# Batch 0's keys and queries stacked on chip, keys and values computed ahead of x, and maxima in eight consecutive beats

## Chip, cores and metric

The kernel runs on all 8 cores of one Trainium2 chip. The metric is device microseconds of the slowest core. The cores exchange nothing: each computes 256 of the 2,048 rows of the output, and all eight read the same kind of inputs at the same time.

## The reference, cut to what matters

Two layers of cross-attention and a mixture of experts on `x` (4 batches x 512 rows x 128), with a context of 4 x 154 x 96:

```python
x = x + xattn0(layernorm(x), ctx)   # 16 heads of 8, with biases
x = x + ffn0(layernorm(x))          # top-1 of 8 experts, capacity 256 rows each, first come first served
x = x + xattn1(layernorm(x), ctx)   # 8 heads of 64
x = x + ffn1(layernorm(x))          # shared expert + top-4 of 16, in groups
```

Only `ffn0` couples rows: whether a row still finds room with its expert depends on the choices of all rows before it. So each core computes layer 0's attention and the experts' logits for all four batches, and all the rest for its own 256 rows alone.

## The kernel before, in words

**The long stage.** Layer 0's attention over all batches is cut into 8 jobs (batch b = k // 2, half of the heads h = k % 2). A job has 10 score tiles (`TILES`), one per beat. In a beat TensorE multiplies one tile of scores (`score`, L679), ScalarE takes its exponential (`exp`, L451), and at fixed beats of each job TensorE multiplies exponentials with values (`unit`, L692). The softmax's maxima come ahead: eight times per job TensorE forms raw scores (`maximum`, L663) and VectorE reduces them (L1077); then `maxima_turn` (L711) transposes them, ScalarE writes them negated into `negm` (L474), and SyncE copies them by DMA into the rows of `qst` below the queries, from where the score matmul adds them. The job's first score waits for that copy (`a_ng_st`).

**The order is written by hand.** A loop over beats from `FIRST_BEAT` to `LAST_BEAT` stands in the program of each of TensorE, ScalarE and VectorE, and each step has its beat in a constant (`MAX_AT`, `MAX_TURN`, `VALUES_AT`, `TURN_LAST`, ...). Job k's beats are shifted by 10 k. Every engine takes its steps in this order and waits on semaphores. The maxima of job k stand at beats 10k-18 to 10k-9, so those of job 0, and six of job 1's, come before beat 0, the first score.

**What must be there first.** Keys and queries are split into a float16 part and its float16 remainder (`kp`, `qp`), and a stacked operand (`kst`, `qst`: for each head 24 rows high, low, high) holds what one matmul needs. The stacking moves rows between partitions, and it is done through DRAM: SyncE writes `kp` into `k_parts` (L279) and reads it back into `kst` (L301); for each batch it writes `qp` into `q_parts` (L285, three DMAs) and reads it back into `qst` (L292, two DMAs). 

**The front, engine by engine.** SyncE loads the context (all batches), batch 0 of x, the constants, the rest of x; ScalarE's queue loads `w_kv` and `w_first`. VectorE: statistics of batch 0 (L1031, L1034, L1036), low halves of the keys (L1058), `scaled` (L1043: subtract mean, multiply by `rstd`), then batches 1 to 3. GpSimd: zeroes `keys` (L348), raises the variance to the power -0.5 (L353), zeroes `v0` (L357), scales batch 3 (L364). TensorE: 6 fillers (`stay_awake`, L568: matmuls of zeros whose result nobody reads), keys (L575), 6 fillers, then for each of the batches 0, 1, 2: `turn_in` (transposes, L589), half of a batch's values (`values_in`, L603), 3 fillers, `queries` (L613). ScalarE copies each result out of PSUM (L403 keys, L411 transposed rows, L415 queries, L423 values), VectorE forms the remainder (`query_low`, L1048). Batch 3 is turned at beat -13, its queries stand at -10, values of batch 3 at beats 57 and 58.

**The tail.** After the last job's exponentials the core goes through its own rows: experts, layer 1's attention, layer 1's experts. The change leaves it alone.

Of the kernel before, what the change touches and what calls it, by code (L numbers as in the profile page):

```python
# [98 lines left out]
AWAKE = {"loads": 6, "rows": 6, "turned": 3, "first": 1, "rows1": 2, "raw": 1, "weighed": 1,  # L99
# [40 lines left out]
def build(nc, x, xT, ctxT, w_kv, w_first, w_kv1, w_late, be, cf, cb, kones, out):  # L140
    qd = nc.dram_tensor("q_parts", [B, NG0, GH, len(QPART), HD0, NQ], F16, kind="Internal").ap()
    kd = nc.dram_tensor("k_parts", [GH, len(KPART), HD0 * NG0, B * NK], F16, kind="Internal").ap()
    es = ExitStack()
    with es:
        def sb(name, shape, dt=F32):
# [37 lines left out]
        kp = sb("kp", [P, 2, B * NK], F16)  # L183
# [68 lines left out]
            "ld_ctx ld_x0 ld_x ld_xr ld_wkv ld_wf ld_wl ld_wkv1 ld_cf ld_cb ld_be "  # L252
# [18 lines left out]
        def _(sp):  # L271
            sp.dma_start(ctx, ctxT).then_inc(s["ld_ctx"], 16)
            sp.dma_start(xs[:, 0:QT, :], x[:, 0:QT, :]).then_inc(s["ld_x0"], 16)
            sp.dma_start(cfs[:], cf).then_inc(s["ld_cf"], 16)
            sp.dma_start(xs[:, QT:, :], x[:, QT:, :]).then_inc(s["ld_x"], 16)

            for t, part in enumerate(KPART):
                sp.wait_ge(s[("k0_hi", "k0_lo")[part]], 2)
                sp.dma_start(kd[:, t], kp[:, part, :]).then_inc(s["k_wr"], 16)  # L279

            def write_queries(b, part):
                sp.wait_ge(s[("q0_hi", "q0_lo")[part]], b + 1)
# [5 lines left out]
            def stack_queries(b):  # L288
                sp.wait_ge(s["q_wr"], 16 * len(QPART) * (b + 1))
# [10 lines left out]
            def stack_keys(a):  # L300
                sp.dma_start(kst[HR * a:HR * a + HR, :, a * NK:(a + 1) * NK],  # L301
                             kd[a].rearrange("t (d g) (b k) -> (t d) (g b) k", g=NG0, b=B)).then_inc(s["k_st"], 16)

            sp.wait_ge(s["kst_zero"], 1)
            sp.wait_ge(s["k_wr"], 16 * len(KPART))
            sp.dma_start(kst[KR:KM], kones.bitcast(F16).unsqueeze(1).broadcast_to([GH, B * NG0, CW]))\
                .then_inc(s["kones_st"], 16)
            stack_keys(0)
            stack_keys(1)
            write_queries(0, 0)  # L310
            write_queries(0, 1)
# [32 lines left out]
        def _(pool):  # L344
# [4 lines left out]
            pool.wait_ge(s["ld_cf"], 16)  # L349
# [30 lines left out]
            g.memset(s1[:].rearrange("p t (g c) -> p t g c", g=G1)[:, :, :, ROWS:], 0.0).then_inc(s["pads"], 1)  # L380
            pool.wait_ge(s["ld_xr"], 16)
# [1015 lines left out]
```

## Time and profile before

| | us |
|---|---|
| three timed runs, median (lowest to highest) | 172.2 (171.7 to 173.86) |
| the profiled execution, its own time | 171.49 |
| its span, first to last instruction of the slowest core (core 5) | 169.6 |
| spans of the eight cores | 165.1 to 169.6 |
| busy on core 5: TensorE / weight loads / VectorE / ScalarE / GpSimd | 148.2 / 82.8 / 104.3 / 78.5 / 30.6 |

Every row starts with the time since the core's first instruction, then how long the piece lasted. A row that merges several instructions ("x4") gives their joint length. A matmul of float32 appears as two records. In brackets stands how long the engine had been idle and what ended it. The times of the execution and of the span differ by 1.9 us, which is what lies around the first and the last instruction.

### The profile page before, as it was taken

To read this page: it belongs to the slowest core of one execution; us is meant where nothing else is said; L and a number is where in the kernel's file an instruction comes from. 1 tells how busy PE (TensorE), PEld (TensorE's weight loads), DVE (VectorE), ACT (ScalarE), POOL (GpSimd) and SP (SyncE) were. 2 spreads that over 40 slices of the span, in tenths; PEclk is the share of its full clock that TensorE was granted. 3 is DMA by queue.
4 is the path that set the end of the run, shared out by engine and by line. 5 is a ranking of instruction groups with operands and counts; after the bars stand their busy time and mean duration, and the time that the engine had idled before them with its cause. 6 is when DMAs were issued, how large, how long until landed. Compare 5 with 4: busy or idle time off the path is not lost.

```text
span 169.6 us, 2713 instructions; the slowest of 8 cores (165.1 to 169.6 us)
## 1 busy us (share of the span) xinstructions
PE 148.2 (87%) x956; PEld 82.8 (49%) x956; DVE 104.3 (61%) x296; ACT 78.5 (46%) x174; POOL 30.6 (18%) x35
## 2 busy tenths in 40 slices
PE   6374998796999998999979999899999969999883
PEld 1223575355533434343244463422477749967673
DVE  2059671596596868588785963264436867355860
ACT  3020023230286766666665747778312548315800
POOL 8326429800000075000100000000000300010500
PEclk9999999997599999999999999999999999999999
DMA  5872278403203950403113061000000000000001
GB/s 128 87 231 85 42 145 205 129 1 97 94 0 95 326 165 0 146 0 86 64 27 123 0 188 71 6 4 0 0 0 4 0 0 0 4 0 0 2 4 31
DMA packets 8189, 10.98 MB, mean 65 GB/s; under 512 B 2440, under 2 KB 6912, under 8 KB 8048
## 3 DMA queue, kind: packets, MB, share of 16 engines
q1 hardware_dynamic: 7904, 10.42, 22.5%
q10 hardware_dynamic: 272, 0.39, 0.8%
q8 instruction: 8, 0.13, 0.3%
q14 instruction: 5, 0.04, 0.1%
HBM read 8.56 MB, written 2.18 MB: 63 GB/s over the span
## 4 chain that ended last, share of the span: by engine, by line
PE 66%; DVE 18%; DMA 5%; ACT 4%; issue 3%; POOL 1%; SPq 0%; DVEq 0%; ACTq 0%; POOLq 0%
PE banks L692 13%; PE banks L679 10%; PE banks L663 8%; DVE mx L1077 6%; DMA xs<-x 5%; PE banks L603 5%; PE banks L568 4%; PE banks L613 3%; PE banks L910 3%; PE banks L977 2%; DVE xn L1043 2%; PE banks L848 2%; ACT pt L451 2%; PE banks L888 2%; PE banks L728 1%
## 5 line engine op out<-in xcount | busy, mean ns | idle before, releaser
L1077 DVE TENSOR_REDUCE mx<-banks 128x4 f32<-128x616 f32 x64 | 48.5, 795 | 19.0 <-PE banks L663 18.8
L451 ACT ACTIVATE pt<-banks 128x512 f32<-128x512 f32 x80 | 45.0, 593 | 20.0 <-PE banks L679 19.6
L679 PE MATMUL banks<-asked,keys 128*128 128x512 f16 x80 | 30.6, 390 | 0.8 <-ACT pt L451 0.6
L663 PE MATMUL banks<-keys,asked 128*128 128x308 f16 x128 | 28.3, 306 | 3.1 <-DVE mx L1077 3.1
L692 PE MATMUL banks<-pt,v 128*32 128x512 f32 x192 | 25.6, 605 | 0.0
L663 PEld LDWEIGHTS banks<-keys,asked 128*128 128x128 f16 x128 | 12.0, 104 | 14.5 <-DVE mx L1077 6.7
L568 PE MATMUL banks<-zeros 128*128 128x512 bf16 x44 | 17.1, 509 | 2.1 <-DVE zeros L1051 1.2
L679 PEld LDWEIGHTS banks<-asked,keys 128*128 128x128 f16 x80 | 8.1, 104 | 21.2 <-ACT pt L451 15.6
L385 POOL TENSOR_TENSOR rstd<-ve,consts_f 128x2 f32<-128x2 f32 x3 | 2.1, 709 | 82.9 <-DVE ve L1036 82.9
L603 PEld LDWEIGHTS banks<-wkv,ctx_wide 112*128 112x128 f32 x64 | 10.3, 240 | 1.6 <-issue 1.5
L603 PE MATMUL banks<-wkv,ctx_wide 112*128 112x36 f32 x64 | 10.1, 312 | 0.8 <-ACT v L423 0.8
L382 POOL TENSOR_SCALAR xr<-xr,w_first_s 128x2048 f32<-128x2048 f32 x1 | 5.4, 5447 | 27.2 <-DMA xr<-xT 27.2
L1031 DVE BATCH_NORM_STATS2 st<-xs 128x6 f32<-128x128 f32 x22 | 5.0, 279 | 7.8 <-DMA xs<-x 7.7
L568 PEld LDWEIGHTS banks<-zeros 128*128 128x128 bf16 x44 | 5.5, 135 | 7.3 <-issue 2.8
L480 ACT ACTIVATE oT<-banks 128x512 f32<-128x512 f32 x8 | 4.8, 598 | 8.1 <-PE banks L692 8.1
L1043 DVE TENSOR_SCALAR xn<-xs,mv,rstd 128x128 f32<-128x128 f32 x18 | 7.2, 585 | 1.3 <-POOL rstd L385 0.8
L415 ACT ACTIVATE qp<-banks,w_first_s 128x512 f16<-128x512 f32 x4 | 2.8, 688 | 11.3 <-PE banks L613 11.3
L411 ACT ACTIVATE lnT<-banks 128x512 f32<-128x512 f32 x4 | 2.4, 600 | 9.8 <-PE banks L589 9.8
L692 PEld LDWEIGHTS banks<-pt,v 128*32 128x32 f32 x192 | 3.8, 108 | 6.1 <-issue 3.2
L1177 DVE TENSOR_TENSOR mxr<-banks,lnT 128x256 f32<-128x256 f32 x8 | 3.3, 421 | 5.5 <-PE banks L747 5.3
L353 POOL TENSOR_TENSOR rstd<-ve,consts_f 128x4 f32<-128x4 f32 x4 | 4.1, 1024 | 12.6 <-DVE ve L1036 12.6
L613 PE MATMUL banks<-lnT,w_first_s 128*128 128x512 f32 x8 | 5.9, 826 | 0.0
(176 smaller groups left out, 206.8 us busy)
## 6 DMA issues: line engine op xcount, KB each, us to landing
w_late_s<-w_late SPq DMA_DIRECT2D x4, 596.0 KB, 4.2
q_parts<-qp SPq DMA_DIRECT2D x12, 128.0 KB, 2.4
asked<-q_parts SPq DMA_DIRECT2D x8, 192.0 KB, 3.4
xr<-xT SPq DMA_DIRECT2D x1, 1024.0 KB, 5.5
xs<-x SPq DMA_DIRECT2D x1, 768.0 KB, 9.6
consts_b<-const_b SPq DMA_DIRECT2D x1, 608.0 KB, 5.1
k_parts<-kp SPq DMA_DIRECT2D x3, 154.0 KB
keys<-k_parts SPq DMA_DIRECT2D x4, 115.5 KB
```

Source lines behind the costliest of these rows:

```text
L382: g.tensor_scalar(xr[:], xr[:], bo0c, None, ALU.add).then_inc(s["xr_bias"], 1)
L451: a.activation(pt0[:, t % PT, :], ps[SCORES[t % 2]], ACT.Exp, scale=SCALE0).then_inc(s["a_exp"], 1)
L568: mm(ps[bank], zeros[:, 0:P], zeros[:], start=True, stop=True)
L603: last = mm(ps[VALUES_BANK[b]][:, w * n:(w + 1) * n], ctx_wide[:, b, WINDOW_AT[w]:WINDOW_AT[w] + P], wv0[:, WINDOWS[w][1]], start=True, st ...
L613: mm(ps[(1, 5)[b % 2]][:], wq0, lnT0[:, b % 2, :], start=True, stop=True).then_inc(s["q0_ps"], 1)
L663: last = mm(ps[MAXIMA[t % 2] + r][:, 0:2 * NK], qst[:, b, g, i * P:(i + 1) * P], kst[:, B * g + b, r * 2 * NK:(r + 1) * 2 * NK], start=Tru ...
L679: mm(ps[SCORES[t % 2]], kst[:, B * g + b, j * P:(j + 1) * P], qst[:, b, g, :], start=True, stop=True).then_inc(s["a_s"], 1)
L692: last = mm(ps[VALUES][c:c + VW, :], v0[:, k // 2, 2 * (k % 2) + g, 2 * ENTRY[j, z]:2 * ENTRY[j, z] + 2] .rearrange("p a w -> p (a w)"), p ...
L910: last = mm(ps[g][:, f * (HD1 + 1):(f + w) * (HD1 + 1)].rearrange("p (w d) -> p w d", w=w), pt1[:, i, c * P:(c + 1) * P], v1[:, WINDOW[j]: ...
L1031: v.bn_stats(st[:, first + i, :], xs[:, first + i, :]).then_inc(s[f"ln_st{k}"], 1)
L1043: ts(dst, xs[:, t, :], mv[:, t, 0:1], rstd[:, t:t + 1], ALU.subtract, ALU.mult)\
L1077: v.reduce_max(mx[:, k % 2, :, m % 2, m // 2].rearrange("p (r a) -> p r a", r=2), banks[:, at:at + 2, 0:2 * NK].rearrange("p r (a k) -> p ...
```

## The change

- **Batch 0 on chip.** `w_kv` and `w_q` are copied so that each group of four heads has its columns three times in stacked order (`wk3` by VectorE, `wq3` by ScalarE). One matmul per group then gives the stacked rows at once in PSUM (96 rows). ScalarE writes the high part, multiplied by a 0/1 column (`lowk`, `lowq`), VectorE subtracts it, and the result is the stacked operand. For the keys VectorE then makes four masked copies (`kd_st`, 96 x 616 float16 each) into `kst`; the queries go straight into `qst`. Nothing of batch 0 goes through DRAM. Batches 1 to 3 keep that way, with keys of three batches.
- **Order of loads.** SyncE: context of batch 0, x of batch 0, context of batches 1 to 3, x of batches 1, 2, 3 one by one (each now contiguous in DRAM), rest of the constants, mask rows (`kones`). ScalarE's queue: `w_kv`, first part of the constants, first part of `w_first`, its rest.
- **Front on TensorE.** 8 fillers, stacked keys of batch 0, keys of the others, the values of batches 0 and 1 (all 32 matmul pairs' worth, four halves), 4 fillers once the variance is there, `turn_in(0)`, 2 fillers, four stacked query matmuls. Then the loop of beats.
- **Into the loop.** Batch 1 is turned at beat -12, its queries at -9; batch 2 at 5 and 7; batch 3 at 15 and 17. Statistics of batch 2 at beat -6, of batch 3 at 3. Values of batch 2 at -13 and -10, of batch 3 at -7 and -2. GpSimd scales batches 1, 2, 3 (before: 3 alone). `v0` is zeroed by VectorE.
- **Maxima** at 10k-15 to 10k-8, eight beats in a row, so five of job 1's come before beat 0.
- SyncE issues `load_queries(k + 1)` after job k's negated maxima for k = 0, 1, 2 (before: batch 1 ahead of all, batch 2 after job 0's, batch 3 after job 1's). Job 2's first maximum waits for `q_st2` and now for the stacked keys.

```diff
-MAX_AT = [-18, -17, -16, -14, -13, -12, -10, -9]
+MAX_AT = [-15, -14, -13, -12, -11, -10, -9, -8]
-VALUES_AT = {(2, 0): -8, (2, 1): -6, (3, 0): 57, (3, 1): 58}
-VALUES_IN = {2: -4, 3: 60}
-VALUES_BANK = (4, 4, 4, 0)
-TURN_LAST, QUERIES_LAST, LOW_LAST, ROUTER_IN, ROUTER_FOLD = -13, -10, -9, -5, -3
+VALUES_AT, VALUES_IN = {(2, 0): -13, (2, 1): -10, (3, 0): -7, (3, 1): -2}, {2: -9, 3: -1}
+STATS_AT = {-6: 2, 3: 3}
+TURN_AT, TURNED_AT = {-12: 1, 5: 2, 15: 3}, {-11: 1, 6: 2, 16: 3}
+QUERIES_AT, HIGH_AT, LOW_AT = {-9: 1, 7: 2, 17: 3}, {-8: 1, 8: 2, 18: 3}, {-7: 1, 9: 2, 19: 3}
+QUERIES_BANK = (None, 1, 0, 0)
+DIRECT_BANK = (1, 5, 4, 0)
+VALUES_BANK = (6, 7, 4, 5)
-AWAKE = {"loads": 6, "rows": 6, "turned": 3, "first": 1, ...
+AWAKE = {"loads": 8, "rows": 0, "scale": 4, "turned": 2, "first": 2, ...
...
# SyncE
-            sp.dma_start(ctx, ctxT).then_inc(s["ld_ctx"], 16)
-            sp.dma_start(xs[:, 0:QT, :], x[:, 0:QT, :]).then_inc(s["ld_x0"], 16)
-            sp.dma_start(cfs[:], cf).then_inc(s["ld_cf"], 16)
-            sp.dma_start(xs[:, QT:, :], x[:, QT:, :]).then_inc(s["ld_x"], 16)
+            sp.dma_start(ctx[:, 0:1, :], ctxT[:, 0:1, :]).then_inc(s["ld_c0"], 16)
+            sp.dma_start(xs[:, 0:QT, :], x[0].rearrange("p (t d) -> p t d", t=QT)).then_inc(s["ld_x0"], 16)
+            sp.dma_start(ctx[:, 1:, :], ctxT[:, 1:, :]).then_inc(s["ld_ctx"], 16)
+            for b in range(1, B):
+                sp.dma_start(xs[:, QT * b:QT * b + QT, :], x[b].rearrange("p (t d) -> p t d", t=QT))\
...
+            sp.dma_start(cfs[:, cf_first:], cf[:, cf_first:]).then_inc(s["ld_cf"], 16)
+            sp.wait_ge(s["kst_zero"], 1)
+            sp.dma_start(kst[KR:KM], kones...).then_inc(s["kones_st"], 16)
...
-            write_queries(0, 0)
-            write_queries(0, 1)
-            stack_queries(0)
-            load_queries(1)
...
-                if k == 0:
-                    load_queries(2)
+                if k < B - 1:
+                    load_queries(k + 1)
...
# TensorE
+            for g in range(NG0):
+                last = mm(ps[2 + g // 2][0:KR, g % 2 * NK:(g % 2 + 1) * NK], wk3[:, g * KR:(g + 1) * KR], ctx[:, 0, :],
+                          start=True, stop=True)
...
             pe.wait_ge(s["ld_ctx"], 16)
+            mm(ps[5][:, 0:(B - 1) * NK].rearrange("p (b k) -> p b k", b=B - 1), wkv[:, 0:D], ctx[:, 1:, :],
+               start=True, stop=True).then_inc(s["k0_ps"], 1)
...
+            for b in range(2):
+                for half in range(2):
+                    values_in(b, half)
+            stay_awake(0, AWAKE["rows"])
+            pe.wait_ge(s["ln_ve0"], 1)
+            stay_awake(0, AWAKE["scale"])
...
+            turn_in(0)
+            pe.wait_ge(s["k0_lo"], 1)
+            stay_awake(5, AWAKE["turned"])
+            pe.wait_ge(s["ln_T0"], 1)
+            for g in range(NG0):
+                mm(ps[DIRECT_BANK[g]][0:KR, :], wq3[:, g * KR:(g + 1) * KR], lnT0[:, 0, :], start=True, stop=True)\
+                    .then_inc(s["qd_ps"], 1)
...
# ScalarE
+            def direct_high(g):
+                act.wait_ge(s["qd_ps"], g + 1)
+                if g >= 2:
+                    act.wait_ge(s["qd_lo"], g - 1)
+                a.activation(qh[:, g % 2, :], ps[DIRECT_BANK[g]][0:KR, :], ACT.Identity, bias=bqm[0:KR, g:g + 1],
+                             scale=lowq[0:KR]).then_inc(s["qd_hi"], 1)
...
# VectorE
+            v.memset(v0[:].rearrange("p b g e w -> p (b g e w)").bitcast(U32), 0).then_inc(s["v0_zero"], 1)
+            dve.wait_ge(s["ld_wkv"], 16)
...
+                v.tensor_copy(wk3[:]..., wk...).then_inc(s["wk3"], 1)
...
+            for a in range(GH):
+                ts(kst[0:KR, 0:NG0, a * NK:(a + 1) * NK], kk[:], head[0:KR, a:a + 1], None, ALU.mult)\
+                    .then_inc(s["kd_st"], 1)
...
+            for g in range(NG0):
+                dve.wait_ge(s["qd_hi"], g + 1)
+                stt(qst[0:KR, 0, g, :], ps[DIRECT_BANK[g]][0:KR, :], bqg[0:KR, g:g + 1], qh[:, g % 2, :],
+                    ALU.add, ALU.subtract).then_inc(s["qd_lo"], 1)
```

## Rows read from the trace of the kernel before

**Rows 1.** The cores: span and mean granted clock.
```profile
core 0: 165.4 us, clock 0.979
...
core 5: 169.6 us, clock 0.980
```
**Rows 2.** The chain that ended last, core 5: start, length, what.
```profile
1.51 8.50 DMA xs<-x
```
**Rows 3.** Timeline of core 5: the loads' first users, VectorE beside GpSimd.
```profile
1.40 4.37 POOL L348 MEMSET keys<- 128x5120 uint32 x1
...
7.12 2.42 PE L575 MATMUL banks<-ctx_wide,wkv 112*128 112x308 f32 x4 [3.20 <-DMA ctx_wide<-ctxT]
...
10.04 0.87 DVE L1031 BATCH_NORM_STATS2 st<-xs 128x6 f32<-128x128 f32 x4 [7.73 <-DMA xs<-x]
...
12.64 2.66 POOL L357 MEMSET v<- 128x3072 f32 x1
12.72 3.22 DVE L1043 TENSOR_SCALAR xn<-xs,mv,rstd 128x128 f32<-128x128 f32 x4 [0.43 <-POOL rstd L353]
...
23.89 1.11 DVE L1043 TENSOR_SCALAR xn<-xs,mv,rstd 128x128 f32<-128x128 f32 x4
```
**Rows 4.** Timeline of core 5: the same matmuls early and late.
```profile
1.18 2.74 PE L568 MATMUL banks<-zeros 128*128 128x512 bf16 x6 [1.18 <-DVE zeros L1051]
...
15.43 1.11 PE L589 MATMUL banks<-consts_f,xn 128*128 128x128 f32 x4 [2.23 <-DVE xn L1043]
...
16.33 1.76 PE L603 MATMUL banks<-wkv,ctx_wide 112*128 112x36 f32 x8
...
19.17 1.91 PE L613 MATMUL banks<-lnT,w_first_s 128*128 128x512 f32 x2
...
29.26 1.02 PE L613 MATMUL banks<-lnT,w_first_s 128*128 128x512 f32 x2
...
30.12 0.98 PE L603 MATMUL banks<-wkv,ctx_wide 112*128 112x36 f32 x8
```
**Rows 5.** Timeline of core 5: copies between a matmul and its next user.
```profile
27.23 0.75 DVE L1048 SCALAR_TENSOR_TENSOR qp<-banks,w_first_s,qp 128x512 f16<-128x512 f32 x1 [2.23 <-ACT qp L415]
...
30.32 0.69 ACT L415 ACTIVATE qp<-banks,w_first_s 128x512 f16<-128x512 f32 x1 [2.27 <-PE banks L613]
```
**Rows 6.** Timeline of core 5: the first reductions, the first score.
```profile
31.47 5.03 DVE L1077 TENSOR_REDUCE mx<-banks 128x4 f32<-128x616 f32 x7 [3.48 <-PE banks L663]
...
45.45 0.63 PE L679 MATMUL banks<-asked,keys 128*128 128x512 f16 x1
```
**Rows 7.** Windows of core 5: busy PE, PEld, DVE, ACT, POOL, then granted clock, DMA.
```profile
38.00:40.00 2.00, 0.64 (x7) 0.35 (x4) 2.00 (x4) 0.27 (x1) 0.00 (x0) 1.00 0.03 10
...
44.00:46.00 2.00, 2.00 (x9) 0.96 (x8) 1.27 (x2) 0.18 (x1) 0.00 (x0) 0.50 0.58 192
```
**Rows 8.** Windows of core 5, as Rows 7: from first exponential to last.
```profile
46.00:120.20 74.20, 70.51 (x492) 28.48 (x494) 51.03 (x123) 51.16 (x106) 6.17 (x2) 0.99 0.24 74
```
**Rows 9.** Groups of the page: VectorE's reductions.
```profile
L1077 DVE TENSOR_REDUCE mx<-banks 128x4 f32<-128x616 f32 x64 | 48.5, 795 | 19.0 <-PE banks L663 18.8
```
**Rows 10.** Timeline of core 5: SyncE's queue after job 0's maxima.
```profile
38.60 0.71 SPq L324 DMA_DIRECT2D asked<-negm  x1
...
42.87 0.81 SPq L292 DMA_DIRECT2D asked<-q_parts  x2
```
**Rows 11.** DMA issues of the page: median us to landing.
```profile
asked<-q_parts SPq DMA_DIRECT2D x8, 192.0 KB, 3.4
```
**Rows 12.** Timeline of core 3: batch 0 of x has landed.
```profile
7.99 0.68 DVE L1031 BATCH_NORM_STATS2 st<-xs 128x6 f32<-128x128 f32 x3 [5.68 <-DMA xs<-x]
```
**Rows 13.** Line L679 on core 0, then on core 5: first to last start.
```profile
L679 PE MATMUL banks<-asked,keys x80: 376/379/390, 41.8 to 115.6; 128*128 128x512 f16 x80
...
L679 PE MATMUL banks<-asked,keys x80: 376/379/634, 45.5 to 119.8; 128*128 128x512 f16 x80
```
**Rows 14.** Timeline of core 0: its first half of values.
```profile
14.36 0.98 PE L603 MATMUL banks<-wkv,ctx_wide 112*128 112x36 f32 x8
```

More of the change, by code:

```diff
@@ L96 @@
 WL_PARTS = 4
-AWAKE = {"loads": 6, "rows": 6, "turned": 3, "first": 1, "rows1": 2, "raw": 1, "weighed": 1,
+AWAKE = {"loads": 8, "rows": 0, "scale": 4, "turned": 2, "first": 2, "rows1": 2, "raw": 1, "weighed": 1,
          "rows2": 8, "turned2": 3, "choice": 3}
@@ L169, in build @@
         wv1 = wkv1[:, H1 * HD1:].rearrange("c (g a d) -> c g a d", g=G1, a=GH)
+        bqg, bqm = (wf[:, wf_at[n]] for n in ("bqg", "bqm"))
+        wq3, wk3 = sb("wq3", [P, NG0 * KR]), sb("wk3", [CR, NG0 * KR])
         ident, center, minus_half, prior = (cfs[:, cf_at[n]] for n in ("ident", "center", "minus_half", "prior"))
+        lowq, lowk, head = (cfs[:, cf_at[n]] for n in ("lowq", "lowk", "head"))
+        cf_first, wf_first = cf_at["center"].start, wf_at["wo"].start
         identb, before, onesb = (cbs[:, cb_at[n]] for n in ("ident", "before", "ones"))
@@ L609, in queries @@
                 pe.wait_ge(s["ln_T0"], b + 1)
-                if b >= 2:
-                    pe.wait_ge(s["q0_hi"], b - 1)
-                    pe.wait_ge(s["q0_lo"], b - 1)
-                mm(ps[(1, 5)[b % 2]][:], wq0, lnT0[:, b % 2, :], start=True, stop=True).then_inc(s["q0_ps"], 1)
-            stay_awake(6, AWAKE["rows"])
-            for b in range(B - 1):
-                turn_in(b)
-                values_in(b // 2, b % 2)
-                stay_awake(6, AWAKE["turned"])
-                queries(b)
-            values_in(1, 1)
+                if b == 1:
+                    pe.wait_ge(s["qd_lo"], 1)
+                mm(ps[QUERIES_BANK[b]][:], wq0, lnT0[:, b % 2, :], start=True, stop=True).then_inc(s["q0_ps"], 1)
+            for b in range(2):
[4 more added lines that the diff above has]
+            stay_awake(0, AWAKE["scale"])
+            pe.wait_ge(s["ld_cf0"], 16)
+            pe.wait_ge(s["wq3"], len(QPART))
+            turn_in(0)
[5 more added lines that the diff above has]
+                    .then_inc(s["qd_ps"], 1)
             def keys1():
@@ L783, in _ @@
                         values_in(b, half)
-                if beat == TURN_LAST:
-                    turn_in(B - 1)
-                if beat == QUERIES_LAST:
-                    queries(B - 1)
-                if VALUES_AT[2, 1] < beat < 0:
-                    pe.wait_ge(s["q0_hi"], B)
-                    pe.wait_ge(s["q0_lo"], B)
-                    stay_awake(SCORES[1], AWAKE["first"])
+                if beat in TURN_AT:
+                    turn_in(TURN_AT[beat])
+                if beat in QUERIES_AT:
+                    pe.wait_ge(s["ld_wf"], 16)
+                    queries(QUERIES_AT[beat])
                 if beat == ROUTER_IN:
-                    pe.wait_ge(s["q0_hi"], B - 1)
-                    pe.wait_ge(s["q0_lo"], B - 1)
+                    pe.wait_ge(s["q0_lo"], 1)
+                    pe.wait_ge(s["ld_cf"], 16)
+                    pe.wait_ge(s["ld_wf"], 16)
                     mm(ps[1][:, 0:E0], center, wg, start=True, stop=True).then_inc(s["wgc_ps"], 1)
@@ L1297, in _constants @@
     cf[:, at["minus_half"]] = -0.5
+    for a in range(GH):
+        cf[HR * a:HR * (a + 1), at["head"].start + a] = 1
+        for t in range(len(QPART)):
+            rows = slice(HR * a + HD0 * t, HR * a + HD0 * (t + 1))
+            cf[rows, at["lowq"]] = QPART[t]
+            cf[rows, at["lowk"]] = KPART[t]
     order = _token_tiles(core)
@@ L1352, in ctx_rows @@
         return np.concatenate([v, np.zeros((CR - DC - 1, *v.shape[1:]), np.float32)], axis=0)
-    w_first = pack(W_FIRST, {"wq": a["L0_xattn_Wq"], "wo": a["L0_xattn_Wo"], "woT": a["L0_xattn_Wo"].T,
+    bqg = a["L0_xattn_bq"].reshape(NG0, GH, 1, HD0)
+    bqg = np.repeat(bqg, len(QPART), axis=2).transpose(1, 2, 3, 0)
+    bqm = np.zeros_like(bqg)
+    for t in range(len(QPART)):
+        if QPART[t]:
+            bqm[:, t] = bqg[:, t]
+    bqg, bqm = bqg.reshape(KR, NG0), bqm.reshape(KR, NG0)
+    below = np.zeros((P - KR, NG0), np.float32)
+    w_first = pack(W_FIRST, {"bqg": np.concatenate([bqg, below]), "bqm": np.concatenate([bqm, below]),
+                             "wq": a["L0_xattn_Wq"], "wo": a["L0_xattn_Wo"], "woT": a["L0_xattn_Wo"].T,
                              "wg": a["L0_ffn_wg"], "bq": a["L0_xattn_bq"][:, None], "bo": a["L0_xattn_bo"][:, None],
```

242 lines of the change are left out of this document (136 added, 106 removed).

## Prediction, made blind

> **What bounds the kernel now.** I read the cores first, then the chain of waits, then the timeline of the first 50 us, then windows. The execution is as long as its slowest core, core 5 with 169.6 us; core 0 needs 165.4 [rows 1]. The first and last start of the score matmul on both [rows 13] show where the 4.2 us lie: core 0 starts its scores at 41.8, core 5 at 45.5; first to last score takes 73.8 and 74.3, and from the last score to the end both need 49.8. So the kernel is a front up to the first score, a loop of 74 us and a tail of 50 us, and only the front differs from core to core.
>
> The front is a chain of latencies. On core 5 it begins with the load of x's first batch, which lands at 10.0 [rows 2]; then statistics, scaling, transposes, queries, their trip through DRAM, and the first reduction of maxima at 31.47; the first score comes 14.0 us later, at 45.45 [rows 6]. TensorE's speed matters in it. The same work has two lengths [rows 4]: half a batch of values 1.76 us at 16.3 and 0.98 at 30.1, one query matmul (two records) 1.91 at 19.2 and 1.02 at 29.3. These are the 1.2 and the 2.4 GHz level, though the granted clock isn't shown lowered so early. Later it is: from 44 to 46 it stands at 0.50, after a stretch (38 to 40) in which TensorE was busy 0.64 us of 2 [rows 7].
>
> The loop is TensorE's: 70.5 busy us of 74.2, VectorE and ScalarE 51 each [rows 8]. There, work added to TensorE costs its length; work on the other two costs only where TensorE waits for it.
>
> **The change, part by part.**
>
> (a) *Front up to the first reduction.* Batch 0's trip through DRAM goes (write, read back, today up to 7.7 us: 42.87 - 38.60 for the three writes, then 3.4 to land [rows 10, 11]). What is late next is TensorE, which now has to do the keys and two whole batches of values before it turns x. Its new order on core 5:
> - The other batches' context lands third in SyncE's queue, with the context of batch 0 and x of batch 0 ahead: 0.53 MB in all, the same bytes that today end with x's landing. That was 10.0 on core 5 and 7.99 on core 3 [rows 2, 12]. I take 10.0. The stacked keys of batch 0 (616 columns like today's keys, 2.42 us [rows 3]) fit ahead of it if `wk3` is ready by 7.5.
> - Key matmul, 462 of 616 columns: 1.8 (fast 0.9).
> - Four halves of values: 4 x 1.76 = 7.0 slow, 4 x 0.98 = 3.9 fast [rows 4]; I take 5.5, as the cores were at either level at this time.
> - Four fillers: six took 2.74 slow [rows 4], so 1.8 slow, 0.9 fast; taken 1.3. They start when the variance is there, which is earlier.
> - Transposes 1.11 slow, half of it fast; 0.9. Copy by ScalarE about 0.6 (its like, with bias, 0.69 [rows 5]).
> - Four stacked query matmuls of 512 columns: about 1.8 each slow and 0.9 fast; one slow and three fast, 4.5.
> - The last high part 0.69, its remainder 0.75 [rows 5], hand-overs 0.3: 1.7. VectorE makes all four remainders before its first reduction. First maxima matmul 0.3.
>
> Sum: 10.0 + 1.8 + 5.5 + 1.3 + 0.9 + 0.6 + 4.5 + 1.7 + 0.3 = 26.6, against 31.5: **-4.9**. All slow it is 10.0 + 1.8 + 7.0 + 1.8 + 1.1 + 0.6 + 7.2 + 1.7 + 0.3 = 31.5, no gain; all fast with the landing of core 3, 20.2.
>
> VectorE lies beside this. Its new pieces have no row: three copies for `wk3` and four masked copies of 616 float16. By elements, a float32 scaling of 128 takes 1.11 / 4 = 0.28 [rows 3], and a reduction of 616 from PSUM 0.795 [rows 9]; so a masked copy lies between 0.25 and 0.8, four between 1.0 and 3.2, taken 1.6. Keys' remainder and x's scaling then end at about 14.3, the values on TensorE at 17.3: hidden by 3.0 us. At the upper end it is 15.9, still hidden; only if the values run fast (end at 14.8) does up to 1.1 show.
>
> The scaling itself shows a stall that goes: four instructions took 3.22 us while GpSimd zeroed `v0`, which ended at 15.30, and 1.11 at 23.89 [rows 3]. The Trainium skill, page "SBUF — State Buffer", section "Who interferes with whom", says why: VectorE's two-port copies and scalings and a GpSimd instruction exclude each other for a whole instruction. The trace agrees, since the first transpose starts at 15.43. It speaks against one part of the change: GpSimd zeroes `keys` until 5.77 [rows 3], and the `wk3` copies are of the excluded kind, so they would start no earlier than 5.8 and end near 6.5. That leaves 1.0 us of the cover above, so the sum is the same.
>
> (b) *First reduction to first score.* VectorE's queue sets it. Before the first score TensorE has to issue 13 maxima, the last of them once 11 are reduced. In that time VectorE also has batch 1's remainder (0.75) and batch 2's statistics (0.87 + about 0.5): 11 x 0.80 + 0.75 + 1.4 = 10.95, with about 1.0 of hand-overs 12.0, against 14.0 today: **-2.0**. Beside it: job 0's eighth reduction ends at 6.4, its turn, copy and DMA of 8 KB (issue 0.71) end some 4 us later, so the copy of the negated maxima has 1 to 2 us of cover. TensorE's own work in the stretch: 13 maxima of 616 columns (0.27 fast, 0.51 slow), four halves of values, turn, queries, router and fillers: 3.5 + 3.9 + 0.6 + 0.9 + 0.9 = 9.8 fast and about 18 slow. So the range is 11 to 18 us, -3.0 to +4.0.
>
> (c) *Loop.* Added to TensorE: two turns (0.6 each) and two query matmuls (0.9 each), 3.0; one maximum more behind beat 0, 0.3. Removed: two halves of values, 2.0. ScalarE gets 2 x (0.6 + 0.69), gives back 1.0; VectorE gets about 3; GpSimd the scaling of batches 1 to 3. All of that lies beside TensorE but comes in its order: two times `turn_in` waits for a negated maximum that ScalarE copies a beat before, 0.3 each, 0.6. With eight maxima in a row the last one (beat 2 of ten) is reduced while TensorE already stands at the turn of beat 3: 0.80 of reduction against about 0.3 of other work leaves a wait of 0.5, of which later waits for the exponentials swallow some 0.2; seven times 0.3 is 2.1. In return the normalising at beat 4 no longer queues behind a maximum, which helps the four attention turns that wait for it, -1.3. Job 2's first maximum (beat 5) waits for batch 1's queries, which are now written only after job 0's negated maxima: 4.3 + 3.4 = 7.7 us after that DMA's issue [rows 10, 11]. Beat 5 comes about 8 to 9 us after it, so this costs nothing, or 1 where the landing is late. Sum: 3.0 + 0.3 - 2.0 + 0.6 + 2.1 - 1.3 = **+2.7**, ends 0.5 and 6.
>
> (d) *Tail*: nothing moves, 49.8.
>
> Total -4.9 - 2.0 + 2.7 = -4.2: the profiled execution would take 171.5 - 4.2 = 167.3, and from the median of the runs, 172.2 - 4.2 = 168.0. I predict 167.5.
>
> **Rivals.**
>
> *All fast.* TensorE reaches the 2.4 GHz level before the values, since it now has eight fillers instead of six and no 2 us gaps while it waits for x. For it: core 0 was fast at 14 us even today [rows 14]. Against it: it has to hold for all eight cores, and core 5 was still slow at 19 us [rows 4]. With the landing at 10.0: 10.0 + 0.9 + 3.9 + 0.9 + 0.6 + 0.6 + 3.6 + 1.5 + 0.2 = 22.2, -9.3; with -2.5 and +2.2 for the rest, -9.6: 162.5.
>
> *All slow, the one that ends slower.* One core stays at 1.2 GHz to its first score. The front gives nothing (31.5), the ramp 4.0 more, the loop 2.7 more: +6.7, 178.9. It ends slower than before once the slow level holds from the values into the ramp for more than about 8 of its 12 us. For it: today's core 5 was slow at 19 us, and again at 44 to 46 [rows 4, 7]. Against it: the new order has hardly a gap.
>
> *The loop takes it back.* If nothing swallows the wait at the turns (7 x 0.5 = 3.5 instead of 2.1), the four attention turns gain nothing and batch 1's queries come 1 late, the loop costs 2.7 + 1.4 + 1.3 + 1.0 = 6.4, in all -0.5, so 171.3. ScalarE's two busier jobs speak for it, its 23 idle us of 74 against [rows 8].
>
> *It doesn't do what it says*: the loads stand in the way. Keys of the other batches come third in a queue; if their context lands at 13 instead of 10, the chain waits with it, +3.0: 170.5. The spread of 7.99 to 10.04 over the cores is all that speaks for it.
>
> **How the numbers follow.** Forecast 0.50, all fast 0.22, the loop takes it back 0.17, all slow 0.06, late loads 0.05. A run can tell from no change what differs by over 2%, so below 168.8 or above 175.6. Of the forecast 0.42 lies below 168.8 and 0.08 within; all fast is below; of the loop's rival 0.02 below and 0.15 within; of the late loads 0.03 within and 0.02 above; all slow above. Faster 0.66, within 2% 0.26, slower 0.08. The range has to take in most of all fast and of the loop's rival: 162 to 172, with about 0.1 left out above and 0.1 below; the forecast's own is 165.5 to 169.5.
>
> **What the profile after would show.** Right, if on the slowest core the first reduction stands near 26.6 and the first score near 38.6; values of batches 0 and 1 end near 17.3; no DMA stands between scaling and first maximum; the scores take about 77 us from first to last, and the tail 49.8. A wait of about 0.5 us of TensorE for VectorE at each turn of maxima shows the term of eight in a row; a wait of ScalarE or TensorE for `q_st2` at beat 5 shows the late queries. Wrong in (a), if TensorE waits for VectorE's scaling instead of the other way round, or for the context beyond 10; in (b), if first reduction to first score takes more than 13, with TensorE busy throughout; in (c), if scores take over 80 or under 75.

## The result, and the profile after

The change makes the kernel slower: 184.9 us (median of 4 runs, 183.0 to 185.4) against 171.9 on the same chip, a ratio of 1.076 [1.067, 1.085]. The forecast was 167.5, from 162 to 172. It was wrong in sign. Ratios compare only executions in the usual state of each kernel and leave out those in which a die or the whole chip ran some per cent longer; medians are over all runs.

The cores of the kernel after, span and clock:

```profile
core 5: 174.9 us, clock 0.951
...
core 7: 182.4 us, clock 0.905
```

The profiled execution took 184.37 us. Its slowest core, 7, is read in the three stretches of the prediction and set against core 5 of before [rows 1, 6, 13].

The score matmul and the front, kernel after, core 7 (first a line's instances with their first and last start, then the timeline):

```profile
L725 PE MATMUL banks<-asked,keys x80: 376/379/634, 49.3 to 130.9; 128*128 128x512 f16 x80
```
```profile
1.40 4.37 POOL L360 MEMSET keys<- 128x5120 uint32 x1
...
3.00 2.62 DVE L1107 MEMSET v<- 128x3072 uint32 x1 [0.70 <-issue]
...
5.54 0.55 DVE L1111 COPY wk<-wkv 112x128 f32<-112x128 f32 x3
...
9.42 1.91 PE L614 MATMUL banks<-ctx_wide,wkv 112*128 112x462 f32 x2 [1.93 <-DMA ctx_wide<-ctxT]
...
9.86 1.25 DVE L1122 TENSOR_SCALAR keys<-kk,consts_f 96x616 f16<-96x616 f16 x4
...
11.12 6.88 PE L644 MATMUL banks<-wkv,ctx_wide 112*128 112x36 f32 x32
...
19.50 1.06 PE L632 MATMUL banks<-consts_f,xn 128*128 128x128 f32 x4
...
21.25 3.77 PE L668 MATMUL banks<-lnT,wq 128*96 128x512 f32 x8
...
26.54 2.20 DVE L1142 TENSOR_REDUCE mx<-banks 128x4 f32<-128x616 f32 x3
```

The front ends at 26.54, 4.9 us earlier than [rows 6]. Then the gain is lost: from first reduction to first score 22.8 us against 14.0 (+8.8), from first to last score 81.6 against 74.3 (+7.3), from there to the end 51.5 against 49.8 (+1.7). Together +12.8, the difference of the two spans.

Where the 8.8 us went, the timeline of the same core, GpSimd, ScalarE, TensorE:

```profile
36.69 1.04 POOL L365 TENSOR_TENSOR rstd<-ve,consts_f 128x4 f32<-128x4 f32 x1 [17.35 <-DVE ve L1090]
...
37.83 3.12 POOL L373 TENSOR_SCALAR xn<-xs,mv,rstd 128x128 f32<-128x128 f32 x4
...
41.01 2.65 POOL L380 MEMSET asked<- 32x3072 uint32 x1
...
43.83 1.13 POOL L384 MEMSET k<- 128x1232 f32 x1
...
44.99 0.18 ACT L500 ACTIVATE wgc<-banks 128x8 f32<-128x8 f32 x1 [9.80 <-POOL k L384]
...
45.23 0.60 PE L851 MATMUL banks<-wgc,w_first_s 128*128 128x8 f32 x2 [7.43 <-ACT wgc L500]
```

Read from the bottom: TensorE stands 7.43 us for the router's copy `wgc`. ScalarE makes it in 0.18 us but waits for GpSimd to zero `wgc` and `k1`. GpSimd, idle for 17.35 us before, zeroes them only behind the scaling of batch 2. The diff put that scaling ahead of the zeroing and moved the statistics it waits for to VectorE's beat -6. All eight cores show this wait of 7.42 to 7.45 us. In it the clock falls, and it stays down behind it, over the values and the first scores (windows of core 7, columns as [rows 7]):

```profile
38.00:40.00 2.00, 0.00 (x0) 0.00 (x0) 0.72 (x2) 0.00 (x0) 2.00 (x3) 0.64 0.40 116
40.00:42.00 2.00, 0.00 (x0) 0.00 (x0) 0.00 (x0) 0.00 (x0) 1.94 (x3) 0.50 0.60 186
...
46.00:48.00 2.00, 2.00 (x12) 1.85 (x10) 0.80 (x1) 0.10 (x2) 0.00 (x0) 0.50 0.00 0
```

In the loop, TensorE's waits on core 7 (us in total, times, longest):

```profile
PE banks L757 <- DVE mx L1142: 5.0, 7, 0.9
```

L757 is the turn of the maxima: seven turns wait 5.0 us in all for the last reduction. Before, none of them waited (the group of L711 below).

### The profile page after: what moved, and what is told of

It reads as the page before. It is cut to its first block, busy times and chain, and to the rows that moved or that the text cites. A ratio compares the mean times of both kernels' runs of the same rounds, so it can differ in the third digit from the quotient of the medians.

```text
span 182.4 us, 2731 instructions; the slowest of 8 cores (174.3 to 182.4 us)
## 1 busy us (share of the span) xinstructions
PE 151.4 (83%) x958; PEld 86.7 (48%) x958; DVE 108.3 (59%) x300; ACT 82.8 (45%) x182; POOL 34.2 (19%) x42
## 4 chain that ended last, share of the span: by engine, by line
PE 60%; DVE 18%; DMA 8%; POOL 5%; issue 4%; ACT 3%; SPq 0%; DVEq 0%; ACTq 0%; POOLq 0%
PE banks L738 10%; PE banks L725 7%; PE banks L711 7%; DVE mx L1142 7%; PE banks L644 6%; DMA ctx_wide<-ctxT 4%; DMA asked<-negm 3%; PE banks L1029 3%; PE banks L602 2%; PE banks L962 2%; PE banks L668 2%; PE banks L900 2%; POOL xn L373 2%; PE banks L764 2%; POOL asked L380 1%
## 5 line engine op out<-in xcount | busy, mean ns | idle before, releaser
L1142 DVE TENSOR_REDUCE mx<-banks 128x4 f32<-128x616 f32 x64 | 49.3, 796 | 24.7 <-PE banks L711 24.4
L711 PE MATMUL banks<-keys,asked 128*128 128x308 f16 x128 | 29.3, 316 | 3.3 <-DVE mx L1142 3.3
L711 PEld LDWEIGHTS banks<-keys,asked 128*128 128x128 f16 x128 | 13.1, 108 | 14.5 <-DVE mx L1142 5.0
L602 PE MATMUL banks<-zeros 128*128 128x512 bf16 x34 | 12.3, 494 | 1.2 <-DVE zeros L1105 1.2
L644 PEld LDWEIGHTS banks<-wkv,ctx_wide 112*128 112x128 f32 x64 | 12.6, 293 | 1.1 <-issue 0.9
L644 PE MATMUL banks<-wkv,ctx_wide 112*128 112x36 f32 x64 | 12.1, 361 | 0.0
L373 POOL TENSOR_SCALAR xn<-xs,mv,rstd 128x128 f32<-128x128 f32 x12 | 9.4, 793 | 0.3
L1133 DVE SCALAR_TENSOR_TENSOR asked<-banks,w_first_s,qh 96x512 f16<-96x512 f32 x4 | 3.0, 748 | 8.6 <-ACT qh L436 8.4
L397 POOL TENSOR_SCALAR xr<-xr,w_first_s 128x2048 f32<-128x2048 f32 x1 | 5.4, 5444 | 12.6 <-DMA xr<-xT 12.6
L1153 DVE RECIPROCAL rec<-banks 128x32 f32<-128x32 f32 x8 | 2.8, 356 | 7.1 <-PE banks L764 7.1
L1029 PE MATMUL banks<-w_late_s,keys 128*128 128x128 f32 x40 | 6.5, 336 | 0.0
L757 PE MATMUL banks<-consts_f,mx 128*32 128x128 f32 x8 | 2.3, 284 | 5.0 <-DVE mx L1142 5.0
```

What stands on the lines that cost most here:

```text
L373: g.tensor_scalar(xn[:, b, i, :], xs[:, t, :], mv[:, t, 0:1], rstd[:, t:t + 1], ALU.subtract, ALU.mult).then_inc(s["ln_xnp"], 1)
L397: g.tensor_scalar(xr[:], xr[:], bo0c, None, ALU.add).then_inc(s["xr_bias"], 1)
L602: mm(ps[bank], zeros[:, 0:P], zeros[:], start=True, stop=True)
L644: last = mm(ps[VALUES_BANK[b]][:, w * n:(w + 1) * n], ctx_wide[:, b, WINDOW_AT[w]:WINDOW_AT[w] + P], wv0[:, WINDOWS[w][1]], start=True, st ...
L711: last = mm(ps[MAXIMA[t % 2] + r][:, 0:2 * NK], qst[:, b, g, i * P:(i + 1) * P], kst[:, key_at(b, g), r * 2 * NK:(r + 1) * 2 * NK], start= ...
L1029: last = mm(ps[6 + q][:, 0:D], hh[:, t, q * P:(q + 1) * P], dnT[:, t, :], start=first, stop=last_one)
```

## The experiments

Ramps run from first reduction to first exponential, a job lasts from its first exponential to that of the next, and the loop goes from the first to the last exponential (start times). By this measure before has ramps of 12.8 to 13.3 us on six cores, 14.0 and 14.7 on cores 7 and 5; a loop of 73.8 to 74.6; after has ramps of 22.2 to 24.7 and a loop of 80.5 to 82.4. "Before" was run again beside the experiments, on three chips: 171.9 us for e1 to e4, 171.4 for e5 to e7, 171.8 for e8 to e10, 173.0 for e11.

**e1_zero_early**: is GpSimd's order the price? The four memsets go ahead of the scaling:

```diff
             rows_scaled(1)
-            rows_scaled(2)
-            pool.wait_ge(s["ln_xnp"], 2 * QT)
+            pool.wait_ge(s["ln_xnp"], QT)
             g.memset(asked[KR:, NG0 * NQ // 2:].bitcast(U32), 0).then_inc(s["qst_zero_late"], 1)
...
             g.memset(k1[:], 0.0).then_inc(s["k1_zero"], 1)
+            rows_scaled(2)
+            pool.wait_ge(s["ln_xnp"], 2 * QT)
```

> GpSimd's four memsets (late rows of the queries, wgc, wogc, k1) stand ahead of the scaling of batch 2, where GpSimd was idle from 19.3 to 36.7 us on core 7. Nothing else changes. Theory A (the router's copy waits for GpSimd): the 7.4 us wait of TensorE ahead of L851 goes on every core, and with it the lowered clock behind it; first reduction to first exponential falls from 22.3 us (it is 26.5 to 50.0 on core 7, 21.2 to 43.4 on core 0) to 12 to 14, and the time from 185 to about 175. Theory B (TensorE's work in this stretch at 1.2 GHz is the price, the wait only covers it): the stretch stays above 18 us and the time above 181.

Measured: 175.85 us against 171.94. Ramps 13.7 to 17.1, loop as after, 80.2 to 81.3. On core 7:

```profile
22.38 1.13 POOL L383 MEMSET k<- 128x1232 f32 x1
...
35.00 0.18 ACT L501 ACTIVATE wgc<-banks 128x8 f32<-128x8 f32 x1 [0.55 <-PE banks L849]
```

Now the copy waits for TensorE's own matmul, and 9.0 us are back. GpSimd's order was the largest price: shown.

**e2_row_on_before**: what do eight maxima in a row cost, without the rest of the change?

```diff
-MAX_AT = [-18, -17, -16, -14, -13, -12, -10, -9]
+MAX_AT = [-15, -14, -13, -12, -11, -10, -9, -8]
```

> The kernel before with one line changed: maxima at -15 to -8, eight beats in a row. Theory R (the turn of the maxima in the next beat waits for VectorE's last reduction): each of jobs 1 to 6 takes 0.7 to 0.9 us longer, the 73.8 us from first to last exponential become 78 to 80, with a wait of 0.6 to 0.7 us ahead of the turn. My term on record was 2.1 less 1.3, so 74.6. Rival (the loop's growth from 73.8 to 80.7 is the turns and queries that moved in, and late data): the loop stays within 1 us of 73.8.

Measured: 177.75 us against 171.94, loop 79.0 to 79.2, 5.3 more than before. The groups of the loop on core 5, first before, then e2 (busy us, mean ns of one, idle before them and its cause):

```profile
L728 PE MATMUL banks<-consts_f,ao 128*128 128x128 f32 x12 | 1.9, 284 | 2.2 <-DVE ao L1092 2.2
L711 PE MATMUL banks<-consts_f,mx 128*32 128x128 f32 x7 | 1.9, 271 | 0.0
```
```profile
L711 PE MATMUL banks<-consts_f,mx 128*32 128x128 f32 x7 | 2.0, 284 | 5.0 <-DVE mx L1077 5.0
L728 PE MATMUL banks<-consts_f,ao 128*128 128x128 f32 x12 | 1.9, 280 | 1.5 <-DVE ao L1092 1.1 <-ACT negm L474 0.4
```

Seven turns of 0.7 us each are lost, and the attention turns (L728) give back 0.7 in all. The remaining 1.0 us of the 5.3 is spread over other waits and wasn't followed up.

**e3_fillers_in_wait**: is it the wait that costs, or the half clock behind it? After, with 34 filler matmuls ahead of the wait for `wgc`.

```diff
                 if beat == ROUTER_FOLD:
+                    pe.wait_ge(s["v0_in"], 6)
+                    stay_awake(SCORES[0], 34)
```

> The changed kernel with 34 fillers ahead of the wait for the router's copy, so that TensorE is busy while it waits (34 x 0.216 = 7.3 us). The wait stays as long. Theory A1 (most of the loss is the wait itself): the granted clock stays at 1.0 through the stretch, and the time falls only by what ran at half clock behind the wait, 2 to 3 us, to 182 or 183. Theory B (the clock is what costs): it falls by 5 or more.

Measured: 183.25 us (182.2 to 184.0), 1.6 less than after by the medians, with ranges that overlap. Job 0 took 9.8 us instead of 10.3 to 10.5, the loop 80.0 to 80.4. The ramps, 20.3 to 24.5, fall in two groups. On four cores the fillers took 7.5 us and ended with the wait. Two of these had a granted clock of 1.00 all through and a ramp of 20.3, where after had 22.2 at best and e1 13.7. By this the wait itself cost about 6.6 us, and the half clock behind it about 1.9 and the 0.7 of job 0. On the other four cores the clock went to 0.50 before or right behind the first filler, the fillers took 9.0 to 9.5 us and ran past the wait. Core 0:

```profile
38.07 9.19 PE L602 MATMUL banks<-zeros 128*128 128x512 bf16 x34
45.43 0.18 ACT L500 ACTIVATE wgc<-banks 128x8 f32<-128x8 f32 x1 [9.71 <-POOL k L384]
47.10 0.28 PE L853 MATMUL banks<-wgc,w_first_s 128*128 128x8 f32 x2
```

So the median of e3 understates what the clock cost.

**e4_zero_early_max_earlier**: e1 with the row one beat earlier, -16 to -9.

```diff
-MAX_AT = [-15, -14, -13, -12, -11, -10, -9, -8]
+MAX_AT = [-16, -15, -14, -13, -12, -11, -10, -9]
```

> As e1_zero_early, with the eight maxima one beat earlier (-16 to -9), still in a row, so that two beats lie between the last one and its turn. If it is the distance to the turn that costs, and not the row: jobs 2 to 6 take the times of the kernel before again (10.2, 9.1, 10.9, less the removed values, 9.5), the loop loses about 0.7 us in each of seven jobs, and the time is 4 to 5 us below e1_zero_early, about 170. If the row itself costs (VectorE as the bound of these beats): no more than 1 us below it.

Measured: 172.62 us, 3.2 less than e1; loop 77.4 to 78.1. The waits on core 1:

```profile
PE banks L726 <- DMA asked<-negm: 1.5, 1, 1.5
...
PE banks L758 <- DVE mx L1143: 0.9, 3, 0.5
```

The turns wait 0.9 us instead of about 5: what cost most was the distance of one beat from the last maximum to the turn, and not the row. (The row itself keeps about 0.6 us: the loops of e7 and e9, with the old spacing, are that much shorter than those of e5 and e8.) The first line is another wait, of job 2's first score for its negated maxima; it ends job 1, which took 11.2 to 11.9 us. SyncE's queue tells why; the kernel after has it too, at the end of core 7's job 1:

```profile
63.96 0.45 SPq L343 DMA_DIRECT2D xr<-xT  x1
...
65.40 0.69 SPq L337 DMA_DIRECT2D asked<-negm  x1
...
71.50 0.39 PE L725 MATMUL banks<-asked,keys 128*128 128x512 f16 x1 [0.55 <-DMA asked<-negm]
```

8 KB, issued 1.4 us behind a load of 1 MB, are used 6.1 us later; TensorE stands idle for the last 0.55 of them. In the kernel before the gap between the two issues was 3.5 us (54.85 to 58.39 on core 5), and no score waited for the copy.

**e5_xt_early** and **e7_old_spacing**: e4 with that load right behind the stacked keys, ahead of the beats; e7 also has the kernel before's `MAX_AT`.

```diff
             for a in range(GH):
                 stack_keys(a)
+            sp.dma_start(xr[:], xT).then_inc(s["ld_xr"], 16)
             for k in range(JOBS):
...
-                if k == 1:
-                    sp.dma_start(xr[:], xT).then_inc(s["ld_xr"], 16)
```

> As e4_zero_early_max_earlier, with the 1 MB load of x transposed issued right behind the stacked keys, ahead of the beats, instead of behind batch 2's queries. Theory D (job 2's negated maxima, 8 KB, are issued 0.6 us behind that load on the same queue and land behind it: core 5 waited 1.8 us for them at 58.2): the wait goes, job 1 takes about 10.0 us instead of 11.2 to 11.9 on all cores, the time falls by 1 to 1.8. Rival (the 8 KB are late because batch 3's queries or the link are slow, whatever stands ahead of them): job 1 stays above 11.

> As e5_xt_early, with the maxima at the beats of the kernel before (-18, -17, -16, -14, -13, -12, -10, -9). If what is left of the row's cost (10.4 and 9.5 in jobs 4 and 5 of e4 with the values gone) is the spacing, jobs 2 to 6 take 10.2, 9.1, 10.9, 8.6, 9.5 or less as in the kernel before. Batch 1's queries are then wanted at beat 2 instead of 4: job 0 grows by 1 to 2 us if they land 7.7 us behind the first negated maxima, and not at all if there is cover. Net within 1.5 us of e5.

Measured: e5 174.1 us, ratio 1.023 [1.006, 1.039]; e7 173.9, ratio 1.020 [0.996, 1.043]. In the traces job 1 is 10.0 us on all cores of both, and the loops are 76.2 and 75.6: the cause of the long job 1 is shown. But the time didn't follow. The ramps lay between 15.7 and 20.8 us, with a granted clock of 0.50 over much of the longer ones. More cores than in e4 had a ramp of about 20 us, five of e7 and four of e5 against two. What the loop gave back, the clock in the ramp took; e6 and e8 test that.

**e6_awake_ramp**: e5 with fillers where TensorE waits for VectorE in the ramp: 6, 1 and 1 behind job 0's second to fourth maximum, 4 at beat -5.

```diff
                         maximum(k, m)
+                        if k == 0 and m in (1, 2, 3):
+                            stay_awake(1, (0, 6, 1, 1)[m])
+                if beat == -5:
+                    pe.wait_ge(s["v0_in"], 6)
+                    stay_awake(SCORES[0], 4)
```

> As e5_xt_early, with 6, 1 and 1 fillers behind the second to fourth maximum of job 0 and 4 at beat -5, where TensorE idled 1.8 and 1.4 us in e4 (core 6: 21.4 to 23.2 and 36 to 37.3) and the granted clock stood at 0.50 from 24 to 44. Theory C (the half clock in the ramp is what makes it 16 to 20 us instead of the 12 on record, and it follows that idle): the clock stays at 1.0 on most cores, first reduction to first exponential falls to 12 to 14 on most, the time by 2 to 4. Rival (the ramp is VectorE's whatever the clock, or the clock falls all the same): within 1 us of e5.

Measured: 169.41 us of 10 runs, ratio 0.988 [0.982, 0.994]: faster than before, by more than the measurement is uncertain. Ramps of 14.3 to 16.0. On core 1 one idle stretch is left, under batch 2's statistics, and the clock falls behind it:

```profile
32.00:34.00 2.00, 0.59 (x5) 0.47 (x6) 1.97 (x8) 0.14 (x1) 1.31 (x2) 0.97 0.68 192
34.00:36.00 2.00, 2.00 (x10) 1.89 (x11) 1.42 (x2) 0.03 (x1) 2.00 (x3) 0.50 0.14 31
```

**e8_awake_more** fills that stretch, **e9_awake_old_spacing** does so with the old spacing, **e10_awake_late_xr** is e8 with the 1 MB load back in its old place.

```diff
+                if beat == -4:
+                    stay_awake(SCORES[0], 7)
```

> e6_awake_ramp with seven more filler matmuls behind beat -4's maxima, in the 1.65 to 2 us in which TensorE waits for VectorE's statistics of batch 2; on six cores of e6 the granted clock fell to 0.50 right behind that idle stretch (33.3 to 40 us) and the ramp from the first reduction to the first exponential was 15.0 to 16.0 us against 14.3 on the two cores on which it stayed at 1.00 until 36. Theory C (that idle stretch is what the clock falls by, and the half clock behind it is the price): ramps of 13.7 to 14.5 us on all cores, job 0 of 9.0 to 9.5 us, median 167 to 168.5. Rival Q (the queue on VectorE is the ramp's length, the clock only rides beside it): ramps stay between 14.3 and 16.0, median 169 to 170, the same as e6.

> e8_awake_more with the eight maxima where the kernel before has them (beats -18,-17,-16,-14,-13,-12,-10,-9) instead of -16 to -9. e7_old_spacing had a loop of 75.6 us against 76.2 of e6 but ramps of 16.1 to 20.8, half of them at half clock. Theory C (the ramps of e7 were long by the clock alone): ramps of 14 to 15.5 (two beats more ahead of beat 0 but no more maxima in them), loop 75.6, median 167.5 to 169. Rival S (the longer approach itself costs the ramp): ramps of 16 or more at full clock, median 170 to 172.

> e8_awake_more without the early issue of the x rows' 1 MB load: it stands behind job 1's negated maxima again, so that job 2's 8 KB wait behind it. Theory D (8 KB behind 1 MB delays the queries' mask row and job 1's scores): job 1 is 11.2 to 11.9 us as in e4 against 10.0, median 1.2 to 1.9 above e8. Rival (at the full clock the negated maxima are asked for early enough, or something else ends last there): job 1 stays at 10.0 to 10.3 and the median is within 0.5 of e8.

Measured: e8 168.5 us (median of 7 runs; 171.8 before, no interval), e9 168.6, ratio 0.988 [0.980, 0.995], e10 170.3, ratio 0.999 [0.993, 1.005]. The ramp is 14.3 us on all eight cores of e8 and e10 and 14.4 on all of e9. The same place on core 1 of e8:

```profile
34.00:36.00 2.00, 2.00 (x12) 0.85 (x10) 1.93 (x10) 0.18 (x1) 0.53 (x1) 1.00 0.39 103
36.00:38.00 2.00, 1.71 (x16) 1.56 (x16) 2.00 (x4) 0.18 (x1) 1.90 (x3) 1.00 0.34 97
```

So the spread of the ramps was the clock's, and seven fillers removed it. e10's job 1 took 10.8 to 11.5 us on four cores, 10.0 to 10.3 on the others: the small transfer behind the large one costs some cores up to 1.5 us. The median of e10 is 1.9 us above that of e8, without an interval for the difference. e9's loop is the shortest, 75.1 us (75.3 on one core) against 75.7, with no gain in the time. That e8 is faster than e6 as a whole isn't shown either: 168.5 and 169.4 are medians from two chips.

**e11_before_awake**: how much of that is the fillers' alone? The kernel before with four of them at beat -6.

```diff
+                if beat == -6:
+                    pe.wait_ge(s["q0_hi"], B - 1)
+                    pe.wait_ge(s["q0_lo"], B - 1)
+                    stay_awake(1, 4)
```

> The kernel before with four filler matmuls in the stretch in which TensorE waits for VectorE in its own ramp (1.36 us ahead of beat -6's maxima on core 5), behind the low parts of batch 2. It asks how much of the 3 us that e8_awake_more and e9_awake_old_spacing stand under the kernel before is the fillers' alone. On the profiled cores of before, six ramps of 12.8 to 13.3 us ran at the granted clock 1.00 and two of 14.0 and 14.7 (cores 7 and 5) had a stretch at 0.50. Theory P (the fillers are worth only what the slowest core lost by the clock): ramps of 12.8 to 13.3 on all cores, loop 73.8, median 0.5 to 1.5 us under the kernel before, 170.5 to 171.3. Rival V (the fillers alone give what e8 has): median 168 to 169.5. Rival N (the clock falls elsewhere or not in most executions): median within 0.4 of before.

Measured: 170.1 us of 12 runs against 172.97 of 17, ratio 0.992 [0.988, 0.997]. Faster, by 1.3 us by the ratio, nearest to theory P, though the ramps, 12.9 to 14.0, didn't all come into its 12.8 to 13.3. The expectation has one thing wrong: the six short ramps of before did not run at 1.00. Each had a stretch at 0.50, which ended before 37; over a whole ramp the granted clock was 0.80 to 0.87. Core 4 of before, whose ramp goes from 28.9 to 41.9 (columns as [rows 7]):

```profile
32.00:34.00 2.00, 2.00 (x9) 1.38 (x8) 1.43 (x3) 0.60 (x1) 0.00 (x0) 0.50 0.39 126
```

The early stretches are there in e11 too (0.75 to 0.87 over its ramps); its four fillers took away the late ones, from 40 on. So e11 is not the old kernel at full clock, and what fillers could still give it is open. The intervals of e9 and of e11 overlap: that the repaired change beats the old kernel once this too has its fillers is not shown.

## Why the prediction was wrong, point by point

**(a) The front: right, 26.54 against 26.6, partly because errors cancelled.** TensorE had the context at 9.42 (10.0 foreseen). Values and fillers ran at a granted clock of 0.50 (12 to 18) and took 6.7 and 1.7 us to the start of what followed, against 5.5 and 1.3; turn and copy 1.75 against 1.5. The queries took 3.6 to the first maximum against 4.5, and from there to the first reduction it was 1.7, where 1.7 and 0.3 stood. VectorE's part stayed hidden: four masked copies took 1.25 us, of the 1.0 to 3.2 given. Over the cores the first reduction came at 20.8 to 26.5, where the ends of the sum were 20.2 and 31.5. The 4.3 us read from [rows 10] for three writes begin with the issue of the negated maxima; nothing in this sum rests on them.

The `wk3` copies began at 5.54 and ended at 6.09, where the shared port was to hold them until 5.8 and let them end near 6.5. That doesn't decide whether they were held: VectorE was zeroing `v` itself until 5.62 (3.00 + 2.62), and GpSimd's memset ended at 5.77, so too little time lies between. The Trainium skill, page "SBUF — State Buffer", section "Who interferes with whom", also says that VectorE's instructions with at most one SBUF input, outside the two-port modes, don't contend with GpSimd. The trace agrees for the memset of `v`: it ran from 3.00 to 5.62, all of it within GpSimd's memset of `keys` (1.40 to 5.77).

**(b) First reduction to first score: the step that failed.** "VectorE's queue sets it" left out what GpSimd's queue holds. The prediction put GpSimd's new scaling "beside TensorE" and never walked its queue: the scaling waits for statistics of beat -6, and behind it stood the zeroing for which the router's copy waits at beat -3. Price: 9.0 us (e1), of which some 2.6 by the half clock behind the wait (from the two cores of e3 at 1.00; an estimate).

The second fault is the baseline. 14.0 us was core 5, which ran at half clock from 40 on (from 44 to 46 in [rows 7]); six cores of before needed 12.3 to 12.9 from first reduction to first score, though they too had some half clock, earlier. The third is where the sum ends. Without the wait and at full clock first reduction to first score is 13.9 (e8, 25.7 to 39.6; 14.3 by exponentials), not 12.0. VectorE's timeline on core 4 of e8:

```profile
25.68 2.90 DVE L1149 TENSOR_REDUCE mx<-banks 128x4 f32<-128x616 f32 x4
29.00 2.21 DVE L1149 TENSOR_REDUCE mx<-banks 128x4 f32<-128x616 f32 x3 [0.42 <-PE banks L711]
31.41 0.80 DVE L1149 TENSOR_REDUCE mx<-banks 128x4 f32<-128x616 f32 x1 [0.20 <-PE banks L711]
32.99 0.75 DVE L1109 SCALAR_TENSOR_TENSOR qp<-banks,w_first_s,qp 128x512 f16<-128x512 f32 x1 [0.78 <-ACT qp L449]
33.66 0.79 DVE L1149 TENSOR_REDUCE mx<-banks 128x4 f32<-128x616 f32 x1
34.37 0.86 DVE L1092 BATCH_NORM_STATS2 st<-xs 128x6 f32<-128x128 f32 x4
...
35.76 2.91 DVE L1149 TENSOR_REDUCE mx<-banks 128x4 f32<-128x616 f32 x4
```

The eleventh reduction, the second of the last row, ends at 37.26, 11.6 us after the first began; VectorE is idle 1.4 us of it. That is the prediction's sum, a little shorter than its 12.0. But the score doesn't follow there. TensorE still has half a batch of values, one more maximum (in e8 the fourteenth), the wait for ScalarE's copy of these values and two fillers:

```profile
37.59 0.98 PE L644 MATMUL banks<-wkv,ctx_wide 112*128 112x36 f32 x8
38.40 0.43 PE L711 MATMUL banks<-keys,asked 128*128 128x308 f16 x2
39.15 0.60 PE L602 MATMUL banks<-zeros 128*128 128x512 bf16 x2 [0.31 <-ACT v L459]
39.59 0.38 PE L725 MATMUL banks<-asked,keys 128*128 128x512 f16 x1
```

These 2.3 us were left out of the path; the prediction counted them only as work of TensorE beside it. On e1's best core, with the row in the change's place, the two parts are 10.9 and 2.2, and its ramp is 13.7. So even without the big wait the ramp is 0.4 to 1.5 us longer than the 12.8 to 13.3 of six cores before, where -2.0 was forecast.

**(c) The loop: the terms of work near, that of the row mis-sized.** For e9, which has the old spacing, no transfer in the way and a full clock, the prediction's terms are +3.0 - 2.0 + 0.6 = 1.6, and it measures 75.1 against 73.8, 1.3. Two errors cancel in this: jobs 0 and 1 grew by 1.4 each, 2.8 for 3.6, and job 5 shrank by 1.5 for 2.0. The terms of the row, 7 x 0.3 = 2.1 less 1.3 given back, came to 5.3 (e2): each wait was 0.7, nothing swallowed it, and only 0.7 was given back. The 8 KB behind the 1 MB load were in no term, since the prediction looked at batch 1's queries in that queue and not at the bulk load issued ahead of job 2's copy. In the kernel after job 1 took 11.1 to 12.6 us on four cores and 10.8 on the others; in e10 it cost up to 1.5. The first beats at half clock add 0.5 to 0.7 (job 0: 10.3 to 10.5 us, 9.8 in e3). These parts overlap: on core 7 they would add up to 8.0, and its loop is 7.5 over 73.8.

**(d) The tail** is 49.4 or 49.5 us behind the last exponential on six cores, as before, but 51.1 on cores 0 and 7. On core 0 the clock falls to 0.57 from 169 to 173 behind a stretch with TensorE busy 2.73 of 4 us. A tail of 51.1 came up in e11 too, which has nothing of the change (cores 0 and 3), so the change isn't needed for it.

**The rivals.** The one that ended slower, "all slow", gave 178.9 by the clock alone; the clock did fall, but by a wait that it didn't name. "The loop takes it back" had the right place with 6.4 us as its worst; it was 7.3. Late loads didn't occur: the context was there at 9.42.

## What to carry to other kernels

When a step is put ahead in an engine's queue, list all that stands behind it there and who waits for each, across engines, down to a memset of 32 columns: here four memsets of 4 us in all, on an engine that had stood idle for 17, held TensorE for 7.4. Read the granted clock of a baseline's stretch on every core, or its price is mixed with its clock: here no core's ramp before ran at 1.00. End a sum at the instruction it is to forecast, not at the engine that was busiest before it. Fill the waits of a ramp only after the waits themselves are gone: 34 fillers in the big wait gave 1.6 us by the median and ran past it on four cores, while nineteen in the small ones made eight ramps equal.

## What was not expected of the hardware

The ramp was 14.3 us on all eight cores once the clock stayed at 1.00, and 15.0 to 16.0 on six of them with one stretch of 1.65 us left idle (e6; on the other two the clock stayed at 1.00 over it and the ramp was 14.3). And a transfer of 8 KB issued 1.4 us behind one of 1 MB in the same queue was used only 6.1 us after its issue, about as long as the large one still ran (7.3 us from its issue to landing, at 71.3). That the large one held it is shown by e5 and e10, in which it was moved away and back.
